# Row sums of three attention steps folded further and summed in one product; a transpose in wider blocks

**Profile.** The page is one execution under the profiler, slowest core; times in us unless marked ns, Lnnn a source line. Parts: engine busy times, 40 slices in busy tenths (PEclk is TensorE's granted clock), DMA queues, the critical chain, the costliest instruction groups (busy, mean ns, idle before and its releaser), DMA issues.

```text
span 224.9 us, 5283 instructions; the slowest of 8 cores (223.0 to 224.9 us)
## 1 busy us (share of the span) xinstructions
PE 218.0 (97%) x2148; PEld 198.9 (88%) x2148; DVE 176.0 (78%) x377; ACT 111.6 (50%) x203; POOL 15.2 (7%) x51
## 2 busy tenths in 40 slices
PE   7999999999999999999999999999999999999992
PEld 7878998899899898999898998999999989999991
DVE  4767999999966999949989969964999963299512
ACT  3678888542632745479467597135842122221210
POOL 3000500000640014000000000000000000000000
PEclk9999999999999999999999999999999999999999
DMA  5999977877766777867878500399600000000002
GB/s 103 239 348 299 273 137 150 144 148 147 145 137 197 221 241 200 217 200 152 156 165 181 146 1 3 101 263 310 265 0 0 0 3 0 0 0 3 0 3 83
DMA packets 13018, 30.27 MB, mean 135 GB/s; under 512 B 1408, under 2 KB 3008, under 8 KB 12736
## 3 DMA queue, kind: packets, MB, share of 16 engines
q1 hardware_dynamic: 12704, 29.67, 52.1%
q10 hardware_dynamic: 288, 0.25, 0.3%
HBM read 29.45 MB, written 11.99 MB: 184 GB/s over the span
## 4 chain that ended last, share of the span: by engine, by line
PE 82%; DVE 10%; DMA 4%; SPq 1%; ACT 1%; issue 1%; ACTq 0%
PE banks L921 32%; PE banks L680 30%; PE banks L803 8%; PE banks L772 8%; DMA raw_kv_VL<-in_wkv_VL_dram 4%; DVE wq_lo L1506 2%; PE banks L790 1%; DVE wkv_lo L1500 1%; DVE probs L1358 1%; DVE x_n L1351 1%; DVE x_stats L1335 1%; PE banks L691 1%; DVE sums L1371 1%; DVE folded L1379 1%; DVE xT_lo L1530 1%
## 5 line engine op out<-in xcount | busy, mean ns | idle before, releaser
L1249 ACT ACTIVATE full<-banks,smalls 128x448 f32<-128x448 f32 x16 | 9.9, 634 | 37.4 <-PE banks L921 28.4
L1130 ACT ACTIVATE probs<-banks 128x672 f32<-128x672 f32 x32 | 20.9, 735 | 12.0 <-PE banks L772 12.0
L1390 DVE RECIPROCAL oT<-banks 128x448 f32<-128x448 f32 (+1 forms) x8 | 22.2, 2775 | 1.7 <-PE banks L790 1.7
L921 PE MATMUL banks<-a_hi,ff_early 128*128 128x448 f32 x64 | 23.3, 364 | 0.0
L921 PE MATMUL banks<-a_lo,ff_early 128*128 128x448 f32 x64 | 23.2, 362 | 0.0
L921 PE MATMUL banks<-b_lo,h 128*128 128x448 f32 x64 | 23.2, 362 | 0.0
L921 PE MATMUL banks<-b_hi,h 128*128 128x448 f32 x64 | 23.2, 362 | 0.0
L1085 ACT COPY keys<-banks 128x375 f32<-128x375 f32 x32 | 14.8, 471 | 15.1 <-PE banks L680 15.1
L772 PE MATMUL banks<-q_full,keys 64*64 64x112 f32 x768 | 21.3, 260 | 0.0
L1089 ACT COPY v<-banks 128x512 f32<-128x512 f32 x24 | 14.1, 587 | 13.3 <-PE banks L680 13.2
L772 PEld LDWEIGHTS banks<-q_full,keys 64*64 64x64 f32 x768 | 18.9, 133 | 2.0 <-issue 0.6
(11 more groups left out here) (192 smaller groups left out, 480.6 us busy)
## 6 DMA issues: line engine op xcount, KB each, us to landing
ff_copy<-in_ff_dram SPq DMA_DIRECT2D x44, 256.0 KB, 5.2
ff_early<-ff_copy SPq DMA_DIRECT2D x12, 512.0 KB, 5.0
h<-ff_copy SPq DMA_DIRECT2D x8, 512.0 KB, 10.5
ctx_in<-in_ctx_dram SPq DMA_DIRECT2D x3, 384.0 KB, 14.7
raw_q<-in_wq_dram SPq DMA_DIRECT2D x4, 256.0 KB, 9.5
raw_o<-in_wo_dram SPq DMA_DIRECT2D x1, 1024.0 KB, 14.4
w<-ff_copy SPq DMA_DIRECT2D x1, 1024.0 KB, 16.3
raw_kv_K<-in_wkv_K_dram SPq DMA_DIRECT2D x3, 256.0 KB, 9.4
```

Of the source, the lines that this page charges most:

```text
L921: made = nc.tensor.matmul(ps, w_of(w[:, k, m * P:(m + 1) * P]), x_of(part[i][:, k, cols]), start=first and i == 0, stop=last and i == 1)
L1130: nc.scalar.activation(probs[:, g % PROBS].rearrange("p h c n -> p h (c n)"), banks[0:SP_, first:first + 2, 0:SC * NQ], ACT.Exp).then_inc( ...
L1249: nc.scalar.activation(full[:, m % 2, :], bank((name, m))[:, 0:ROWS], ACT.Gelu, scale=s[:, m:m + 1]).then_inc(act_emptied, 1)
L1390: nc.vector.reciprocal(rden[:, cols], bank(("S", t))[:, cols]).then_inc(rden_ready, 1)
```

**Starting point.**

| what | value |
|---|---|
| time, median of 3 runs | 227.16 us |
| profiled execution: its own time / span of its slowest core | 226.77 / 224.9 us |
| TensorE busy, share of the span | 97% |
| VectorE busy, share of the span | 78% |
| share of the chain that ended last: TensorE / VectorE / DMA | 82 / 10 / 4% |
| chain: pause between the last cut of the first fold (ends 37.37) and TensorE's product that waited for it | 0.14 us |
| step 2: first of the two fold operations starts; the next operation of VectorE after both starts | 61.82; 63.13 us |
| step 2: low part of the folded sums done; its product starts | 64.19; 68.87 us |
| granted TensorE clock, mean of each core | 0.996 to 1.000 |
| GpSimd: last set-up copy ends, and copy of the small vectors starts once its load has landed | 2.69 and 6.58 us |
| transposes of x on VectorE, 32 of them, between 196 and 210 us | 7.9 us |

**Computes.**

```python
# x [32, 112, 256], ctx [32, 375, 256]; 16 heads of 64; float32
lat = layernorm(_layernorm(x), ln_l_w, ln_l_b)
c   = layernorm(ctx, ln_c_w, ln_c_b)
q, (k, v) = lat @ Wq, split(c @ Wkv, 2)
a = clip(q @ k.T * 64**-0.5, -11, 11)          # per head: 112 x 375
o = softmax(a) @ v                              # = exp(a) @ v / rowsum(exp(a))
x = x + o @ Wo + bo
n = _layernorm(x)
h = silu((n @ w1.T) * w1_s) * ((n @ w2.T) * w2_s)   # 256 -> 1024
h = gelu((h @ h1.T) * h1_s)                     # 1024 -> 1024
h = gelu((h @ h2.T) * h2_s)                     # 1024 -> 1024
x = x + (h @ w3.T) * w3_s                       # 1024 -> 256
```

**Modification.** In steps 2, 4 and 6 VectorE adds each head's 64 folded rows down to 32, in two operations in place. Rows 0 to 63 of `folded_hi` then take the high part of both heads, and rows 64 to 127 of the same tile the low part, and one product with a new block matrix `quarters_r` (built by four copies on GpSimd, for which TensorE waits ahead of step 0) sums high and low parts of all rows. Steps 0, 1, 3 and 5 stay as they are, and so does the last step. In `turn_x` the two transposes of a 32-row block and a 32-column strip, one for each half of the 256 columns, become one with twice the width.

```diff
+SUMMED_AT_ONCE = (2, 4, 6)
...
+        quarters_r = sb("quarters_r", [P, P], F32R)
...
                 nc.gpsimd.tensor_copy(blocks_r[:], blocks[:]).then_inc(blocks_set, 1)
+                for n, h in enumerate((0, 1, 0, 1)):
+                    pool.wait_ge(blocks_set, 4 + n)
+                    nc.gpsimd.tensor_copy(quarters_r[n * BLOCK:(n + 1) * BLOCK, :],
+                                          blocks[h * HALF:h * HALF + BLOCK, :]).then_inc(blocks_set, 1)
+                pool.wait_ge(blocks_set, 8)
...
                     else:
                         pe.wait_ge(fold_cut, t + 1)
-                        for n, part in enumerate((folded_hi, folded_lo)):
+                        if t in SUMMED_AT_ONCE:
+                            last = nc.tensor.matmul(ps[:, 0:GROUP * NQ], quarters_r[:], folded_hi[:].rearrange("p g n -> p (g n)"),
+                                                    start=True, stop=True)
+                        for n, part in enumerate(() if t in SUMMED_AT_ONCE else (folded_hi, folded_lo)):
...
-                pe.wait_ge(blocks_set, 4)
+                pe.wait_ge(blocks_set, 8)
...
                     dve.wait_ge(halves_folded, 2 * t + 2)
-                    nc.vector.tensor_copy(folded_hi[:], folded[:]).then_inc(fold_headed, 1)
+                    head, low = folded_hi[:], folded_lo[:]
+                    if t in SUMMED_AT_ONCE:
+                        n = 2 * SUMMED_AT_ONCE.index(t)
+                        for h in range(2):
+                            to, first, then = (slice(k * BLOCK, (k + 1) * BLOCK) for k in (h, 2 * h, 2 * h + 1))
+                            dve.wait_ge(quarters_folded, n + h)
+                            nc.vector.tensor_tensor(folded[to], folded[first], folded[then], ALU.add).then_inc(quarters_folded, 1)
+                        dve.wait_ge(quarters_folded, n + 2)
+                        head, low = folded_hi[0:HALF], folded_hi[HALF:P]
+                    whole = folded[0:head.shape[0]]
+                    nc.vector.tensor_copy(head, whole).then_inc(fold_headed, 1)
                     dve.wait_ge(fold_headed, t + 1)
-                    nc.vector.tensor_tensor(folded_lo[:], folded[:], folded_hi[:], ALU.subtract).then_inc(fold_cut, 1)
+                    nc.vector.tensor_tensor(low, whole, head, ALU.subtract).then_inc(fold_cut, 1)
...
-                        for h in range(KC):
-                            last = nc.vector.transpose(xT[cols, h, :, rows], x[rows, :, h * P + quad * BLOCK:h * P + (quad + 1) * BLOCK])
-                        last.then_inc(x_turned, 1)
+                        both = x[rows].rearrange("p e (h d) -> p h e d", h=KC)
+                        nc.vector.transpose(xT[cols, :, :, rows], both[:, :, :, cols]).then_inc(x_turned, 1)
```

More of the change, by code:

```diff
@@ L466, in program @@
         halves_folded, fold_headed, fold_cut = sem("halves_folded"), sem("fold_headed"), sem("fold_cut")
+        quarters_folded = sem("quarters_folded")
         rden_ready, o_normed = sem("rden_ready"), sem("o_normed")
```

**Estimate beforehand.** From 37.5 us on the chain was taken as TensorE almost without a gap. Stalls of 1.44 us less 0.60 us of products saved gave 0.84 us net and a forecast of 227.9 us, range 227.1 to 228.7.

**Outcome.** Slower: a run takes 0.59% more time than it did.

| | before | changed |
|---|---|---|
| median of 6 runs each, same chip | 227.12 us | 228.30 us |
| ratio to before, 95% interval | | 1.0059 (1.0035 to 1.0083) |
| profiled execution: own time / span of its slowest core | 226.77 / 224.9 us | 228.09 / 226.3 us |
| first product of the first row sum to first feed-forward product, median of 8 cores | 110.9 us | 112.3 us |
| the tail: end of the last addition on VectorE to the end of the span, median of 8 cores | 3.0 us | 3.8 us |

The account below looks back on a forecast made before the run.

Parts of the forecast that it names:

- 0.84 us net: Whole kernel: 1.44 us lost to TensorE's stalls in steps 2 and 4, less 0.60 us won on row-sum products.
- The products saved: TensorE, steps 2, 4 and 6: one of two row-sum products removed, 0.20 us each, 0.60 us in all.
- The stalls: TensorE's projection waits for the low part of the attention output: 0.69 us late in step 2, 0.75 in step 4.
- just not in step 6: Step 6: low part ends at 128.05, TensorE could start at 128.19, just ahead of 128.26, so no stall.
- the delay: VectorE, steps 2, 4 and 6: two added folds make the low part of the attention output 1.31 us later.
- the folds of before: VectorE's folds of both halves over 64 rows: 1.28 us, 1.31 to the next operation, taken again for the new folds.
- The two folds: VectorE, steps 2, 4 and 6: 1.31 us again, since halving the rows does not shorten the 448 columns.
- The transposes: VectorE under the last layers, where the chain is all TensorE: 16 wide instead of 32 narrow doesn't reach the end.
- The four small copies on GpSimd: Set-up on GpSimd: the copies fit ahead of the load it then waits for.

**Why the prediction held, and where its sum was off.**

The change sums the rows of steps 2, 4 and 6 with one product after two more folds on VectorE, and turns x in 16 wide transposes instead of 32. 227.9 us was forecast, 227.1 to 228.7; 228.30 was measured, against 227.12 before: a ratio of 1.0059 (1.0035 to 1.0083), 0.8 to 1.9 us slower. The mechanism of the loss was foreseen. Its size was not: 0.84 us net was forecast (which on the 227.16 us of then makes 228.0, not 227.9), and by the medians of the eight cores the steps lost 1.4 us and the end of the kernel, which was taken to be untouched, 0.7. That the time still lies in the range is partly luck: in the profiled execution before, the slowest core was 1.1 us late ahead of all that the change touches, so that the slowest span grew by 1.4 us where the median core's grew by 2.0; 2.0 us more than 227.12 would be about 229.1, outside the range.

**Main cause.** TensorE waits in steps 2 and 4 for the low part of the attention output, which VectorE makes behind the two added folds. With that low part made ahead of the fold, and all else of the change kept, the stretch from the first row sum to the feed-forward layers fell from 112.3 to 110.4 us (110.9 before the change) and the ratio to 0.9984. With the two folds alone, their results unused, the same stretch took 112.4 us. The second part is at the end of the kernel: the wide transposes by themselves gain 1.0 us (ratio 0.9956) because a load of VectorE's code no longer falls among the last stores; in the changed kernel the load is there, the gain is missing, and the tail, from the end of the last addition to the end of the span, is 3.8 us instead of 3.0.

**The products saved.** One row-sum product fewer, 0.20 us, in each of three steps was forecast; 0.40 became 0.21 in step 2, 0.20 in step 4 and 0.22 in step 6. But of step 6 nothing stayed: step 7's scores took 2.79 us from start to start in place of 2.59. They wait for ScalarE's exponentials to free their banks, and ScalarE, with three reductions ahead of them, starts those 4.17 us behind the first product that transposes the rows of step 6 in either kernel (on the slowest core of each). With one reduction moved away, and the low part made first, the scores took 2.56 us. So 0.4 us stayed of the 0.6 that were counted.

**The stalls.** The prediction had TensorE wait for the low part in steps 2 and 4, and just not in step 6. In steps 2 and 4 that was right: 0.69 and 0.75 us were forecast, 0.78 and 0.86 measured on core 7 (0.73 and 0.90 by the medians of the cores). In step 6 the projection starts 0.02 to 0.03 us later, 0.15 us behind the low part. In all three steps the projection then ran 0.07 us longer, 2.88 us instead of 2.81, its first two products being 0.18 us apart instead of 0.12; no term of the forecast held this. The term that was mis-sized is the delay, taken as 1.31 us from the folds of before; it is 1.40, and with it step 6 comes out 0.02 us late. The two folds are as forecast, 1.30 us. The missing part lies between the cut of the sums and the low part of the output: 0.54 us from start to start before, 0.65 now. The cut writes partitions 64 to 127 now; in the kernel with folds whose results nobody reads it writes 0 to 127, and the step was 0.54 us. The Trainium skill, "VectorE: DVE Perf Modes", section "Two Vector instructions with no wait between them", says that such an instruction starts only when all earlier ones have finished if its output starts in another group of 32 partitions than the last output did; the trace agrees, with 0.65 against 0.54 us, and so do the two folds of before, which write from partition 0 and then from 64 without a wait between them: 0.65 us from start to start.

**The sum in the steps.** Stalls and the longer projections behind them 1.9 us, less 0.6, and 0.2 given back: 1.5 us, where the eight cores show 1.4 (110.9 to 112.3) and 0.84 was forecast.

**The transposes.** The prediction said that they don't reach the end. They do, by their number and not by their duration. The profile shows a queue of instruction loads, eight within the span, and the last of them comes earlier the more instructions VectorE has; so I read it as VectorE's code. Before the change (377 instructions) that load starts 0.65 to 1.04 us behind the end of the last addition, among the last stores, and the span ends 3.0 us behind that addition. With 16 instructions fewer (361) that load is gone (7 loads in place of 8), the span ends 2.2 us behind the addition, and the ratio is 0.9956; with 16 one-element fills added to the wide transposes the load is back, the tail 3.2 us and the ratio 0.9992. In the changed kernel (367) the folds and their waits bring the load back, 1.0 to 1.5 us behind the addition, with a tail of 3.8 us. With the row sums changed and the transposes narrow (383), the load comes 1.1 to 1.3 us ahead of the addition's end, the tail is 2.2 us, and the ratio is 1.0012 although TensorE's pauses are all there. The Trainium skill, "Runtime: NRT & Kernel Launch", section "Instruction fetch mechanics", has code refilled in blocks of 16 KiB, at a cost that is mostly hidden. The loads of the profile's other instruction queue fit that size (18 of them, 0.29 MB), those of this queue are of 8 KB (8, 0.07 MB), and the one among the last stores is not hidden: 0.9 us.

**The set-up.** The four small copies on GpSimd were to fit ahead of the load it then waits for. They did: they end at 4.1 us, and the copy that waits for the load starts at 5.7 us or later on every core.

**What stays open.** Why the changed kernel's tail is 0.7 us longer than that of the kernel before. By core the tail goes with the end of the code load: in the changed kernel the load takes 1.6 to 1.8 us on five cores, with tails of 3.8 to 4.2 us, and 0.3 to 0.7 on the other three, with 3.1 to 3.3; before, it takes over 1.2 us on two cores, and their tails are the longest, 3.7 and 3.3. What makes one load take so much longer than another is not known. These are profiles of one execution each, and the kernel with the low part first, with as many VectorE instructions as the changed one and the load in the same place, had tails of 2.9 to 3.4 us. So the 0.7 us may not be the change's own. That the nine late packets of the store are the share of the DMA engine that fetched the code is read from their number and from the moment they land, right behind the load, and was not tested.

**What to carry to other kernels.**

Work added to an engine off the critical path is priced by what stands behind it in that engine's order. Here an exchange of two operations, with no work removed, turned 1.0059 into 0.9984 (0.9964 to 1.0004). Take a gain in one step to be real only once the next shared engine is looked at: ScalarE, tied to the transposed rows, took 0.2 us back. And look at the end of a kernel by itself, from the last computation to the end of the span: the number of instructions on one engine can decide whether a code load meets the last stores, which here was worth 1 us, nearly as much as all the rest, and makes the effects of two changes not add up (0.9956 and 1.0012 apart, 1.0059 together).

**What the runs showed of the hardware.**

- A code load among the last stores holds up part of them: the last 112 KB store landed in 1.7 to 2.0 us without it or with it ahead, and in 2.4 to 3.7 us with it.
- A fold over 32 partitions of 448 columns takes as long as one over 64: 1.27 us for two, against 1.28.
- An operation of VectorE that follows without a wait starts 0.54 us behind a 448-column one, or 0.65 us if the one before wrote from partition 64 and it writes from partition 0, or the other way round.
- TensorE starts 0.14 to 0.15 us behind the end of the VectorE operation that it waited for, and its first two products of 256 columns then start 0.18 us apart instead of 0.12.
- A VectorE transpose of 32 x 256 float32 takes 0.44 us, 16 of them 7.0 us in all; 32 of 32 x 128 take 7.9 us.
